# A two-step graph network on one core: row sums from a second load, low halves and sums moved to VectorE, and a new order of work

## The diff under test

Row sums of adj are no longer added up by GpSimd and a TensorE product with ones. The natural (not transposed) adj is loaded a second time, at the start, into room that is free then, and ScalarE sums each row with a copy that has an accumulator (`natural`, eleven passes, between the first logits and the first search). The transposed adj now passes through four staging slots, not three. The low halves (`cut_low`) are items of their own in the order, and nine of the 22 are made by VectorE. Nine of the sums after `spread` and `attend` (`DIRECT`) are made by VectorE straight from PSUM, in place of a ScalarE copy and a GpSimd addition. High halves no longer wait for the reciprocal after a trim. The whole order list is written anew; parts of it follow.

```diff
@@ schedule @@
+VECTOR_LOWS = [(0, 2), (0, 3), (0, 4), (0, 5), (0, 7), (0, 8), (1, 1), (1, 2), (1, 3)]
+DIRECT = [('attend', 1, 0), ('attend', 1, 1), ('attend', 1, 2), ('attend', 1, 6), ('attend', 1, 8), ('attend', 1, 9),
+    ('spread', 0, 6), ('spread', 0, 10), ('spread', 1, 6)]
...
-    yield from [C(0, 4), X(4)]
-    yield from trims(1)[0:2]
-    yield from A(0, 2, 1)
-    yield from [I(2), G(2)]
-    yield from A(0, 3, 2)
-    yield from [C(0, 5), C(0, 6), X(0)]
-    yield from trims(1)[2:4] + [I(3), G(3), Y(3)]
-    yield from A(0, 4, 3)
...
+    yield from [('tops', 0, 2), ('natural', 0), ('exp', 0, 2), ('first', 2), ('natural', 1), ('natural', 2)]
+    yield from [('logits', 0, 3), ('tops', 0, 3), ('logits', 0, 4), ('tops', 0, 4), ('exp', 0, 3), ('first', 3)]
+    yield from [('natural', 3), ('natural', 4), ('natural', 5), ('exp', 0, 4), ('logits', 0, 5), ('tops', 0, 5)]
+    yield from [('guess', 0, 0), ('round', 0, 0, 0), ('weights', 1), ('first', 4), ('round', 0, 0, 1), ('exp', 0, 5)]
+    yield from [('logits', 0, 6), ('tops', 0, 6), ('round', 0, 0, 2), ('natural', 6), ('natural', 7)]
+    yield from [('round', 0, 0, 3), ('natural', 8), ('natural', 9), ('natural', 10), ('first', 5), ('window', 0, 0)]
...
+    yield from [('window', 0, 1), ('attend', 0, 2, 0), ('cut_low', 0, 3), ('cut_low', 0, 4), ('attend', 0, 2, 1)]
+    yield from [('turn', 1), ('attend', 0, 2, 2), ('found', 0, 1), ('identity', 2), ('adj', 2), ('low', 'turn', 1)]
+    yield from [('attend', 0, 3, 0), ('attend', 0, 3, 1), ('turn', 2), ('trim', 0, 5), ('cut', 0, 5)]
+    yield from [('cut_low', 0, 5), ('attend', 0, 3, 2), ('low', 'turn', 2), ('attend', 0, 4, 0), ('attend', 0, 4, 1)]
+    yield from [('turn', 3), ('trim', 0, 6), ('cut', 0, 6), ('attend', 0, 4, 2), ('load', 0), ('low', 'turn', 3)]
+    yield from [('trim', 0, 7), ('trim', 0, 8), ('trim', 0, 9), ('trim', 0, 10), ('attend', 0, 5, 0)]
+    yield from [('cut_low', 0, 6), ('cut', 0, 7), ('cut_low', 0, 7), ('attend', 0, 5, 1), ('turn', 4)]
+    yield from [('attend', 0, 5, 2), ('load', 1), ('load', 5), ('identity', 3), ('cut', 0, 8), ('identity', 4)]
+    yield from [('cut_low', 0, 8), ('adj', 3), ('load', 6), ('adj', 4), ('low', 'turn', 4), ('identity', 0)]
+    yield from [('attend', 0, 6, 0), ('attend', 0, 6, 1), ('turn', 5), ('attend', 0, 6, 2), ('adj', 0), ('cut', 0, 9)]
+    yield from [('identity', 1), ('low', 'turn', 5), ('attend', 0, 7, 0), ('attend', 0, 7, 1), ('turn', 6)]
+    yield from [('load', 7), ('attend', 0, 7, 2), ('low', 'turn', 6), ('qk', 1, 0), ('identity', 5)]
+    yield from [('attend', 0, 8, 0), ('cut_low', 0, 9), ('cut', 0, 10), ('cut_low', 0, 10), ('adj', 1), ('kq', 1, 0)]
+    yield from [('load', 8), ('identity', 6), ('attend', 0, 8, 1), ('turn', 7), ('load', 9), ('identity', 7)]
...
+    yield from [('base', 10), ('found', 1, 0), ('spread', 0, 0), ('mix', 0), ('spread', 0, 1), ('spread', 0, 2)]
+    yield from [('mix', 1), ('mix', 2), ('spread', 0, 3), ('mix', 3), ('spread', 0, 4), ('mix', 4), ('spread', 0, 5)]
+    yield from [('spread', 0, 6), ('mix', 5), ('mix', 6), ('spread', 0, 7), ('mix', 7), ('trim', 1, 0), ('cut', 1, 0)]
+    yield from [('trim', 1, 1), ('cut_low', 1, 0), ('spread', 0, 8), ('cut', 1, 1), ('cut_low', 1, 1), ('exp', 1, 4)]
+    yield from [('logits', 1, 5), ('tops', 1, 5), ('mix', 8), ('spread', 0, 9), ('trim', 1, 2), ('spread', 0, 10)]
+    yield from [('exp', 1, 5), ('mix', 9), ('guess', 1, 1), ('round', 1, 1, 0), ('trim', 1, 3), ('carry', 0, 0)]
...
+    yield from [('logits', 1, 9), ('attend', 1, 0, 0), ('tops', 1, 8), ('found', 1, 1), ('exp', 1, 7)]
+    yield from [('attend', 1, 0, 1), ('tops', 1, 9), ('logits', 1, 10), ('attend', 1, 0, 2), ('attend', 1, 1, 0)]
+    yield from [('attend', 1, 1, 1), ('cut', 1, 2), ('trim', 1, 4), ('cut_low', 1, 2), ('attend', 1, 1, 2)]
+    yield from [('cut', 1, 3), ('cut_low', 1, 3), ('exp', 1, 8), ('exp', 1, 9), ('tops', 1, 10), ('exp', 1, 10)]
+    yield from [('trim', 1, 5), ('attend', 1, 2, 0), ('guess', 1, 2), ('attend', 1, 2, 1), ('attend', 1, 2, 2)]
...
+    yield from [('found', 1, 2), ('gamma_beta',), ('spread', 1, 8), ('trim', 1, 6), ('trim', 1, 7), ('cut', 1, 6)]
+    yield from [('cut', 1, 7), ('trim', 1, 8), ('trim', 1, 9), ('trim', 1, 10), ('cut_low', 1, 6), ('cut_low', 1, 7)]
+    yield from [('spread', 1, 9), ('spread', 1, 10), ('cut', 1, 8), ('cut_low', 1, 8), ('cut', 1, 9)]
+    yield from [('attend', 1, 6, 0), ('attend', 1, 6, 1), ('cut_low', 1, 9), ('cut', 1, 10), ('cut_low', 1, 10)]
+    yield from [('attend', 1, 6, 2), ('store', 0), ('attend', 1, 7, 0), ('attend', 1, 7, 1), ('attend', 1, 7, 2)]
+    yield from [('store', 1), ('norm', 0), ('attend', 1, 8, 0), ('attend', 1, 8, 1), ('attend', 1, 8, 2)]
+    yield from [('attend', 1, 9, 0), ('attend', 1, 9, 1), ('store', 2), ('attend', 1, 9, 2), ('attend', 1, 10, 0)]
+    yield from [('attend', 1, 10, 1), ('attend', 1, 10, 2), ('store', 3), ('norm', 1), ('norm', 2), ('norm', 3)]
...
@@ buffers @@
-        ones32 = sb("ones32", [P, 1], FP32)
         slot32 = adj16[:, :, :, :].bitcast(FP32).rearrange("p t a n -> p t (a n)")
-        stage = [prob[:, ADJS[n] % 3, :] for n in range(NT)]
-        rows_added = prob[:, 3, :]
+        stage = [prob[:, ADJS[n] % SLOTS, :] for n in range(NT)]
+        mix_flat = mix[:, :, :].rearrange("p t d -> p (t d)")
+        natural = [slot32[:, n + 2, :] if n + 2 < NT else mix_flat[:, (n - 7) * N:(n - 6) * N] for n in range(NT)]
@@ SyncE @@
+            for n in range(NT):
+                sp.dma_start(natural[n][0:rows(n), :], adj[n * P:n * P + rows(n), :]).then_inc(natural_loaded[n], 16)
...
-                    sp.wait_ge(cut_low, n + 1)
+                elif o[0] == "cut_low":
+                    s, t = o[1:]
+                    n = CUTS[s, t]
+                    r = n % 2
+                    for low_done, m in lows_done(s, t):
+                        sp.wait_ge(low_done, m)
                     sp.dma_start_transpose(attT[:, r, 1, :].rearrange("p (k r) -> p k r", k=NT),
                                            low_of(s, t)[:, 0:NT * P]).then_inc(low_turned[r], 16)
                 elif o[0] == "load":
                     n = o[1]
-                    if ADJS[n] < 3:
+                    if ADJS[n] < SLOTS:
                         turned(sp, 0, ADJS[n])
                     else:
-                        sp.wait_ge(rows_summed, ADJS[n] - 2)
-                        sp.wait_ge(adj_lo, ADJS[n] - 2)
+                        sp.wait_ge(adj_lo, ADJS[n] - SLOTS + 1)
@@ GpSimd @@
-            def adj_sum(n):
-                if ADJS[n] == 0:
-                    return
-                r_ = rows(n)
-                if ADJS[n] == 1:
-                    turned(pool, 0, 3)
-                    first = [m for m in ADJS if ADJS[m] == 0][0]
-                    did(nc.gpsimd.tensor_tensor(out=rows_added, in0=stage[first], in1=stage[n], op=ALU.add))
-                else:
-                    did(nc.gpsimd.tensor_tensor(out=rows_added[0:r_, :], in0=rows_added[0:r_, :],
-                                                in1=stage[n][0:r_, :], op=ALU.add))
-                settle()
-                nc.gpsimd.sem_inc(rows_summed, 1 if ADJS[n] > 1 else 2)
...
+                elif o[0] == "cut_low" and o[1:] not in VECTOR_LOWS:
                     s, t = o[1:]
                     pool.wait_ge(cut_high, CUTS[s, t] + 1)
                     did(nc.gpsimd.tensor_tensor(out=low_of(s, t)[:, 0:N], in0=rows_of(s, t), in1=high_of(s, t)[:, 0:N],
                                                 op=ALU.subtract))
                     settle()
-                    nc.gpsimd.memset(low_of(s, t)[:, N:NT * P], 0.0).then_inc(cut_low, 1)
-                elif o[:2] == ("spread", 0):
-
+                    nc.gpsimd.memset(low_of(s, t)[:, N:NT * P], 0.0).then_inc(cut_low_gpsimd, 1)
@@ ScalarE @@
+                elif o[0] == "natural":
+                    n = o[1]
+                    act.wait_ge(natural_loaded[n], 16)
+                    if n == 0:
+                        act.wait_ge(constants_ready, 2)
+                    r_ = rows(n)
+                    nc.scalar.activation(natural[n][0:r_, :], natural[n][0:r_, :], ACT.Copy,
+                                         accum_out=rinv[0:r_, n:n + 1]).then_inc(rows_summed, 1)
@@ VectorE @@
-                    n = BANK[o]
-                    r_ = rows(NT - 1)
-                    step(nc.vector.memset(rinv[:, :], 1.0))
-                    v.wait_ge(bank_full, n + 1)
-                    did(nc.vector.tensor_scalar(rinv[:, 0:NT - 1], bank[n % BANKS][:, 0:NT - 1], 1e-12, None, ALU.max))
-                    step(nc.vector.tensor_scalar(rinv[0:r_, NT - 1:NT], bank[n % BANKS][0:r_, NT - 1:NT], 1e-12, None, ALU.max))
-                    nc.vector.sem_inc(bank_read_vector, 1)
+                    v.wait_ge(rows_summed, NT)
+                    step(nc.vector.tensor_scalar(rinv[:, :], rinv[:, :], 1.0, 1e-12, ALU.add, ALU.max))
...
```

(139 more changed lines are left out.)

75 lines of the change are left out of this document (68 added, 7 removed).

## What the kernel has to compute

```python
h = relu(layernorm(x))                     # x: 1354 x 512, adj: 1354 x 1354
S = adj + eye(n); R = S / clip(S.sum(axis=1, keepdims=True), 1e-12)
Xf, Xa, Z = h, h, 0
for s in range(2):
    logits = Xa @ W1 @ W2 @ (Xa @ W3).T    # 1354 x 1354
    # keep in each row the largest entries until their softmax mass reaches 0.9,
    # and take the softmax of what is kept
    A = top_p_softmax(logits, 0.9)
    Xf = R @ Xf
    Xa = A @ Xa
    Z = Z + (Xf @ U1s[s] + Xa @ U2s[s])
out = x + layernorm(h + Z) * gamma + beta
```

## Baseline

| | before |
|---|---|
| median of 3 runs | 640.76 us |
| the profiled execution | 641.0 us, span 639.0 us |
| TensorE matmuls busy | 524.5 us (82%) |
| VectorE busy | 520.4 us (81%) |
| ScalarE busy | 223.6 us (35%) |
| GpSimd busy | 201.9 us (32%) |
| chain that ended last | VectorE 41%, TensorE 33%, issue 5%, ScalarE 4%, GpSimd 4%, DMA 2% |
| mean granted TensorE clock | 0.925 of full speed |

### Its profile

One profiled execution on the slowest core, in us unless ns is written; L12 is line 12 of the kernel. 1 busy time (PEld: TensorE's weight loads), 2 busy tenths in 40 slices (PEclk: granted clock), 3 DMA queues, 4 the chain that ended last, 5 costly groups with the idle time before them and its releaser, 6 DMA issues.

```text
span 639.0 us, 7593 instructions
## 1 busy us (share of the span) xinstructions
PE 524.5 (82%) x2361; PEld 238.7 (37%) x2361; DVE 520.4 (81%) x1710; ACT 223.6 (35%) x332; POOL 201.9 (32%) x142
## 2 busy tenths in 40 slices
PE   1879898589809797899999997999959999915980
PEld 1534343134404343344444443444414444402440
DVE  6778799789989545538999883997889999979995
ACT  2727653564133545372112125447131010002210
POOL 0000052133067567100133373003236219208530
PEclk9989999799958899699999999999969999966995
DMA  7010200228344474000000023001314400004551
GB/s 252 5 67 1 67 0 1 46 49 187 79 91 119 110 175 173 0 2 1 1 2 0 2 45 46 0 2 19 74 23 113 163 1 1 1 1 91 91 155 64
DMA packets 72894, 37.04 MB, mean 58 GB/s; under 512 B 65128, under 2 KB 65128, under 8 KB 72848
## 3 DMA queue, kind: packets, MB, share of 16 engines
q1 hardware_dynamic: 72848, 36.52, 23.2%
HBM read 17.88 MB, written 2.77 MB: 32 GB/s over the span
## 4 chain that ended last, share of the span: by engine, by line
DVE 41%; PE 33%; issue 5%; ACT 4%; DVEq 4%; POOL 4%; DMA 2%; ACTq 0%; POOLq 0%; SPq 0%
PE bank L1449 10%; DVE work L955 9%; PE bank L1450 9%; PE bank L1451 9%; DVEq L1362 3%; DVE adj L1225 3%; DVE work L960 3%; DVE ust L1289 2%; DMA prob<-adj_t 2%; POOL adj L704 1%; DVE feat L1440 1%; DVE xT L1363 1%; DVE tops L1319 1%; DVE msk L1126 1%; DVE small L1422 1%
## 5 line engine op out<-in xcount | busy, mean ns | idle before, releaser
L728 POOL TENSOR_TENSOR feat<-feat,copy 128x512 f32<-128x512 f32 x22 | 37.7, 1713 | 119.2 <-ACTq L765 119.2
L1449 PE MATMUL bank<-rhs,attT 128*128 128x512 f16 (+3 forms) x121 | 47.0, 388 | 21.4 <-DMA attT<-xT 20.9
L1449 PE MATMUL bank<-mix,adj 128*128 128x512 f16 (+3 forms) x121 | 46.9, 388 | 7.6 <-ACTq L766 7.6
L763 ACT ACTIVATE copy<-bank,rinv 128x512 f32<-128x512 f32 x22 | 15.1, 686 | 97.0 <-PE bank L1451 96.8
L1198 DVE SCALAR_TENSOR_TENSOR adj<-prob,adj 128x1354 f16<-128x1354 f32 (+1 forms) x11 | 30.7, 2790 | 21.0 <-ACT adj L803 20.4
L1449 PE MATMUL bank<-feat,attT 128*128 128x512 f16 (+3 forms) x121 | 47.4, 392 | 0.0
L1450 PE MATMUL bank<-feat,attT 128*128 128x512 f16 (+3 forms) x121 | 47.2, 390 | 0.0
L1451 PE MATMUL bank<-feat,attT 128*128 128x512 f16 (+3 forms) x121 | 47.0, 388 | 0.0
L1451 PE MATMUL bank<-rhs,attT 128*128 128x512 f16 (+3 forms) x121 | 46.9, 387 | 0.0
L1450 PE MATMUL bank<-rhs,attT 128*128 128x512 f16 (+3 forms) x121 | 46.8, 387 | 0.0
L1450 PE MATMUL bank<-mix,adj 128*128 128x512 f16 (+3 forms) x121 | 46.8, 387 | 0.0
(11 more groups left out here) (294 smaller groups left out, 1258.1 us busy)
## 6 DMA issues: line engine op xcount, KB each, us to landing
prob<-adj_t SPq DMA_DIRECT2D x10, 677.0 KB, 4.7
ust<-u SPq DMA_DIRECT2D x4, 1024.0 KB, 7.8
out<-feat SPq DMA_DIRECT2D x10, 256.0 KB
rhs<-x SPq DMA_DIRECT2D x2, 1024.0 KB, 6.8
ua<-x SPq DMA_DIRECT2D x4, 256.0 KB, 4.1
kq<-x SPq DMA_DIRECT2D x4, 256.0 KB, 5.5
rhs<-x SPq DMA_DIRECT2D x1, 512.0 KB
prob<-x SPq DMA_DIRECT2D x2, 256.0 KB, 6.0
```

The lines of the kernel that those rows point to most:

```text
L728: nc.gpsimd.tensor_tensor(out=feat[:, t, :], in0=feat[:, t, :], in1=copy32[:, n % RING, :], op=ALU.add).then_inc(split, 1)
L763: did(nc.scalar.activation(copy32[:, n % RING, :], src, ACT.Copy, scale=scale))
L1449: nc.tensor.matmul(dst, l_hi, r_hi, start=first, stop=False)
```

## Expected

TensorE (busy 525 us) and VectorE (520 of 639 us) were taken to share the bound, waiting for each other in turn. Gains 3 + 6 + 7 - 5 = 11, plus 2 us for earlier logits: 640.8 - 13 = about 628 us, range 612 to 642.

## Measured

The kernel now needs 3.0% less time.

The kernel after takes 623.11 us (median of 4 runs, 622.12 to 623.2) against 641.3 us for the kernel before, measured beside it (4 runs): a ratio of 0.9704, 95% interval 0.9671 to 0.9738. It is faster by 3.0%, some 18 us. The profiled spans are 621.2 us and 639.0 us, 17.8 us apart.

A forecast was written before the change was run, and what follows sets the result against it.

The forecast's parts named there:

- First term: First step, 40 us from 160 us: TensorE's 18.0 us wait loses some 8 us, early low halves cost about 5; net 3 us.
- Second term: Adj stage, 190 to 262 us: row sums leaving GpSimd's chain and a fourth staging slot shorten TensorE's waits; gain 6 us.
- earlier logits: Logits issued earlier, for which VectorE's maxima wait: an estimated gain of 2 us.
- Third term: VectorE's 9.2 us wait for exponentials at 384 us: logits one spread earlier and a low half on VectorE gain 7 us.
- Fourth term: After 384 us, two low halves and seven PSUM sums cost VectorE about 8 us, less contention returns 3; net loss 5.
- The tail: Norms after the last trims: VectorE's own work, claimed to stay as it is.
- The way to the other side: Early VectorE work delays both searches, late work the last trims, no wait removed there: 648 us; slower by over 1% 0.11.

## Looking back

### Why the prediction was right, and where its terms were not

**The main cause.** Two parts of the change make most of the gain together and neither makes it alone: the new order of the first step, and row sums that GpSimd no longer adds up while adj passes through the staging slots. Row sums moved from GpSimd to ScalarE (with a fourth staging slot) in the old order: 643.8 us, no gain on 640.3 us. The new order with GpSimd's additions and three slots put back: 645.4 us. Both: 623.1 us against 641.3 us. A kernel with the new order in the first step only, no low half on VectorE and no sum straight from PSUM took 626.4 us, 17.4 us less than its twin in the old order. So most of the gain is the first step's order, on condition that the additions are gone and there are four slots (these two were not tried apart in the new order). The new order sets loads of adj and adj's identity sums between the items that feed TensorE; with slots free in time, TensorE doesn't wait behind them, and it was busy for 111.5 us of the 120 us from 160 us on, against 90.7 us. With the additions back, SyncE stood at a load until 200.5 us, the transpose of a low half that was ready at about 194 us went out at 200.9 us behind it, and TensorE waited 8.5 us. That load's other condition had been met at 176.9 us, so it was the addition that held it.

**The total.** I forecast 628 us, 13 us less, and faster with a chance of 0.74. It came to 623.1 us, some 18 us less: right in direction and inside the range of 612 to 642 us. That it came so near is in part luck, for two terms were far off and a third had the wrong sign for one of its parts. By the spans, the 17.8 us are 0.1 up to the sixth `attend` product of the first step, 18.5 from there to the second step's first search, 6.6 from there to its third search, and 7.4 lost behind that.

**First term, the 18.0 us wait before 191 us: forecast 3 us net, measured nothing.** I took 8 us of the wait for time that a low half on VectorE and another ScalarE order would give back. But the sixth `attend` product starts at 191.6 us before and at 191.5 us after. Of the wait only the last 3.8 us were the ScalarE copy that I had taken for its cause. Until then the product's own halves were missing: the trim that follows the second search starts at 177.0 us (177.7 us after), and the turned low half was issued at 183.78 us and landed 3.6 us later, at 187.4 us. In the kernel after both halves had landed at 189.1 us, and TensorE was not ready either: it finished the fifth product at 191.45 us (before: 173.2 us), because it had waited 5.5 and 5.4 us in front of the second and fourth ones (at 149.8 and 173.4 us). These waits are made by the new order. SyncE's timeline in the kernel after, around both:

```profile
144.30 1.38 SPq L557 DMA_TRANSPOSE attT<-copy  x1
145.72 3.46 SPq L565 DMA_TRANSPOSE attT<-prob  x2
...
167.75 1.26 SPq L557 DMA_TRANSPOSE attT<-copy  x1
169.06 1.88 SPq L565 DMA_TRANSPOSE attT<-prob  x1
```

The transpose of the next tile's high half stands in front of the transpose of this tile's low half. There are two buffers for turned halves, so the high half must wait until the product that reads its buffer has ended (144.27 and 167.72 us), and the low half behind it waits too, although it was ready. In the old order each low half follows its high half, and TensorE has no such waits there; no run changes these items alone.

**Second term, the adj stage: forecast 6 us and 2 us for earlier logits, measured 18.5 us.** This is the mis-sized step. I priced named waits of TensorE (8.9 us) at 6 us and put the clock and the row-sum product at nothing. The waits went entirely: 3.3 us in front of the eighth product, and 5.65 us in front of the last `turn`, behind adj's last halves. Left out were two things. One is TensorE's clock. Before, the sixth product ran at a granted clock of 0.78 of the 2.4 GHz level (191 to 201 us), its passes took 0.63 us at first, and it needed 9.6 us; after the change the same product ran at 1.00 with passes of 0.38 us and took 7.8 us. The eighth product, behind the 3.3 us wait, took 9.4 against 7.7 us, and behind the 5.65 us wait the clock was 0.65 from 260 to 270 us (1.00 after): the next two blocks of 12 passes took 3.5 and 4.8 us there, against 1.9 and 2.6 us after. Together that is 7.3 us. The other is the row-sum product itself, 22 small fp32 matmuls of 2.3 us on TensorE (278.6 to 280.9 us) in front of the logits that the first search needs; the kernel after has none. These three make 18.5 us (8.9 + 7.3 + 2.3); smaller differences, a new wait of 1.5 us among them, nearly cancel.

**Third term, the second step's searches: forecast 7 us, measured 6.6 us** (the lead is 18.6 us at the first search, 25.2 us at the third). The size was right, the cause was not. I expected earlier logits and a low half on VectorE to shorten VectorE's 9.2 us wait for exponentials in front of the second search. That wait is gone, but VectorE now waits 3.4 us for the ScalarE half that its own low half needs, and 3.7 us for a product whose sum it took over. The low half gave nothing: with all low halves on GpSimd the second search starts at 370.1 us, against 370.4 us with them. The sums did: with two sums straight from PSUM instead of nine (and all low halves on GpSimd) it starts at 372.9 us, though the second step's first search starts at the same time within 0.2 us.

**Fourth term, VectorE's added work: forecast 5 us lost.** Behind the third search of step two 7.4 us are lost, but the two parts of the term have opposite signs. (My own prices of two low halves at 1.7 us and seven sums at 0.8 us make 9.0 us, not 8.) I booked the sums straight from PSUM as loss; seven of the nine, two of them in front of the second search, gain 6.4 us (618.1 against 624.5 us, all low halves on GpSimd). I priced the low halves by the length of their passes; the nine cost 5 us (623.1 against 618.1 us), because of where they stand. In VectorE's queue the low half of the second step's third tile comes behind a trim and starts at 435.0 us, where GpSimd, in the kernel with all low halves on it, had it done by 418.9 us. Its transpose went out at 436.78 us, TensorE waited 5.65 us for it, and the product took 9.4 us at a granted clock of 0.77 (7.3 us without the wait). VectorE then waited 2.1 us in front of the search for the sum of that product (the kernel after: SyncE, TensorE, VectorE):

```profile
436.78 1.26 SPq L565 DMA_TRANSPOSE attT<-prob  x1
...
440.55 0.58 PE L1416 MATMUL bank<-rhs,attT 128*128 128x512 f16 x1 [5.65 <-issue]
...
450.07 0.75 DVE L1376 SCALAR_TENSOR_TENSOR feat<-bank,rzs,feat 128x512 f32<-128x512 f32 x1 [2.07 <-PE bank L1418]
451.06 1.63 DVE L898 SCALAR_TENSOR_TENSOR work<-xT,tg 128x1354 f16<-128x1354 f32 x1 [0.24 <-DVE feat L1376]
```

With all low halves on GpSimd the same product starts at 434.4 us without a wait, and the search's first full pass is at 447.3 us. The times alone leave the 5 us open, for the intervals of 618.1 and 623.1 us as ratios to the kernel before (0.9591 to 0.9701, 0.9671 to 0.9738) overlap; the chain above is why I take the sign for real.

**The tail: I said it stays, and it grew by 3.9 us** (first trim behind the last search to the end: 70.2 us before, 74.1 us after). It is VectorE's own, as I said: in neither kernel is it idle for longer than 0.8 us at a time there before its last pass. It grew by what stands in VectorE's queue: three sums straight from PSUM of 0.75 us each, and waits of 0.8, 0.7 and 0.4 us beside them; the other differences nearly cancel. TensorE's last five products start 18.1 us after that first trim, against 13.8 us before, since SyncE's queue again has the next high half in front of a low half that GpSimd had ready at 556.8 us (the kernel after; x2 joins two alike issues):

```profile
553.84 7.30 SPq L557 DMA_TRANSPOSE attT<-w_xnat  x2
561.19 3.26 SPq L565 DMA_TRANSPOSE attT<-xT  x2
```

That delay reached VectorE with 0.7 us alone. But the new order of the second step costs in the tail without any sum there. Both with all low halves on GpSimd, the kernel with two direct sums has a tail of 74.2 us, and the kernel with the new order in the first step only has 69.2 us. In the former three VectorE instructions on 128x6 elements, 0.17 us long elsewhere, took 2.7, 1.2 and 1.2 us, each until a GpSimd pass ended; these stretches make 4.6 of the 5 us.

**The way to the other side** that I named, early low halves that delay both searches, is real but small: the second search starts 3.1 us later than before (142.9 against 139.8 us), and the trim after it 0.8 us later.

The Trainium skill's page "PSUM — Partial Sum Buffer", section "Engine vs sequencer instructions", states that the queues of ScalarE, VectorE and GpSimd are strict FIFO. The timelines here agree: in the kernel before, ScalarE's copy at 190.59 us came behind an adj copy that had waited 6.2 us for GpSimd. SyncE's queue, of which this sentence of the page does not speak, behaved alike here: in the kernel with the additions back its transpose went out at 200.92 us, right behind a load that had waited.

### What to carry to other kernels

In a kernel where one list orders in-order queues, an order and a work assignment are one change: test both alone before crediting either, since here each alone gave nothing and together they gave 3%. With two buffers in an in-order queue, look whether an issue for the next item stands in front of one for the current item, for what it waits for holds up both. Size a stall by when the next product of the bottleneck could have started at the earliest, from what it truly needs, and not by the wait's length; then add what the idle time does to TensorE's clock. Price work that moves to a busy engine by its place in that engine's queue as well as by its length, and try each moved kind with and without, for one kind may pay (sums from PSUM) and another may not (low halves).

### What the runs showed of the hardware

- After 18 us without matmuls TensorE's granted clock was 0.78 between 191 and 201 us, part of the time at the lower level of 1.2 GHz: matmul passes of 0.63 us turned into 0.38 us within the product. It cost 9.6 us instead of 7.8 us. A wait of 5.5 us cost the clock as much: in the kernel after, the products behind the waits of 5.5 and 5.4 us ran at 0.76 and 0.74 and took 10.2 and 10.3 us.
- A GpSimd pass over 128x1354 (fp32 in) takes 2.6 us in its short form and 3.65 to 4.18 us beside a busy VectorE (190 to 250 us in the kernel with the additions back). VectorE loses too: a trim pass of 1.6 us took 4.1 us at 184.9 us in the kernel before, beside a GpSimd pass of 3.9 us. The Trainium skill's page "SBUF — State Buffer", section "Who interferes with whom", calls the port pair of the two engines an exclusive lock. The traces agree: a VectorE instruction of 0.17 us can last as long as the GpSimd pass beside it. In the kernel with two direct sums one on 128x6 elements started at 582.61 us and took 2.72 us; the GpSimd pass that had started at 582.54 us ended at 585.29 us. In the kernel after (VectorE, then GpSimd):

```profile
583.00 1.47 DVE L1395 TENSOR_SCALAR tops<-tops 128x6 f32<-128x6 f32 x1
584.51 0.17 DVE L888 TENSOR_SCALAR tops<-tops 128x6 int32<-128x6 int32 x1
...
581.69 2.75 POOL L631 TENSOR_TENSOR prob<-prob,w_xnat 128x1354 f16<-128x1354 f32 x1 [6.54 <-ACT w_xnat L837]
584.50 0.14 POOL L634 MEMSET prob<- 128x54 f16 x1
```

- The second load of adj (7.3 MB more read) is nearly free in itself: DMA carried 304 GB/s in the first 40 us against 129 GB/s before, and a tile landed 16.4 us after its issue (median). The last was issued by 19.3 us, and ScalarE's first pass over one starts at 56.5 us. A ScalarE pass with an accumulator takes 1.3 us and 0.19 us for the read of the accumulator.
